# Query units of two attentions in a PSUM bank of their own, score banks turned by tile

## What was changed

A unit goes to bank 5 (BANK_U) in both attentions and waits for the reader of the unit before it. A score tile's bank is chosen by the tile's number k, not by the slot's, so units don't advance the ring; a tile waits for the reader of the tile `ring` tiles back. The very first unit waits also for the last use of bank 5 in the projection. The order of the instructions on each engine stays, and so does the work.

```diff
--- before.py
+++ after.py
@@ -41,7 +41,7 @@
 RMS_EPS = 1e-6
 MAGIC = 12582912.0
 BIG = 3.0e38
-BANK_T, BANK_O, BANK_Y = 4, 6, 7
+BANK_T, BANK_U, BANK_O, BANK_Y = 4, 5, 6, 7
 
 
 class Attention:
@@ -737,8 +737,8 @@
                         pe.wait_ge(s.un_lo, v - 1)
                     turn(BANK_T + v % 2, work[0], v % 2).then_inc(s.un_tp, 1)
 
-        def scores_bank(a, slot):
-            return slot % 4 if a.ring == 4 else 2 * (slot % 2)
+        def scores_bank(a, k):
+            return k % 4 if a.ring == 4 else 2 * (k % 2)
 
         def prob_ring(a, k):
             return k % (2 if a is A3 else 4)
@@ -750,19 +750,16 @@
             def slot(i, n, first, units, tail):
                 item = None if tail else a.back(i, n, units, tail)
                 if item:
-                    old = None
-                    k = n - a.ring
-                    while k >= (0 if first else -a.n) and not old:
-                        old = a.back(i, k, units, tail)
-                        k -= a.ring
-                    if old and old[1] == "tile":
-                        pe.wait_ge(reader, 16 * old[0] + old[2] + 1)
-                    elif old:
-                        pe.wait_ge(m.s.un_pre, NT * (old[0] + 1) + old[2] + 1)
-                    elif m is not None and n == 0:
+                    _, kind, k = item
+                    if kind == "unit":
+                        if first and k == 0:
+                            pe.wait_ge(m.s.un_lo, NT)
+                        pe.wait_ge(m.s.un_pre, NT * (i + 1) + k)
+                    elif not first or k >= a.ring:
+                        pe.wait_ge(reader, 16 * i + k + 1 - a.ring)
+                    elif m is not None and k == 0:
                         pe.wait_ge(m.s.un_pre, NT)
-                    bank = scores_bank(a, n)
-                    _, kind, k = item
+                    bank = scores_bank(a, k) if kind == "tile" else BANK_U
                     if kind == "tile":
                         if m is not None and k % HG == 0:
                             pe.wait_ge(m.s.un_hi, NT * i + k // HG + 1)
@@ -1210,14 +1207,14 @@
                         act.wait_ge(s.turned, 16 * i + k - 3)
                     if a is A3 and not (first and k < 2):
                         act.wait_ge(s.probs_lo, 16 * i + k - 1)
-                    bank = scores_bank(a, n)
+                    bank = scores_bank(a, k)
                     dst = s.prob[:, prob_ring(a, k), :]
                     src = dst if a is A0 else PSflat[:, bank * 512:bank * 512 + a.keys]
                     act.activation(dst, src, ACT.Exp, bias=peak[:, k % 4:k % 4 + 1], scale=scale,
                                    accum_out=total[:, k % 4:k % 4 + 1]).then_inc(s.exped, 1)
                 elif item and a is A3:
                     act.wait_ge(m.s.un_mm, NT * (i + 1) + item[2] + 1)
-                    act_squares(act, scores_bank(a, n), item[2] % 2, m.s.un_sq)
+                    act_squares(act, BANK_U, item[2] % 2, m.s.un_sq)
                 if m is not None:
                     act_convert(act, m, i, n, units and not tail)
 
@@ -1670,7 +1667,7 @@
                         dve.tensor_reduce(peak[:, k % 4:k % 4 + 1], PSflat[:, bank * 512:bank * 512 + a.keys], AX.X,
                                           ALU.max, negate=True).then_inc(s.peaked, 1)
                 elif item and a is A0:
-                    dve_unit(dve, a, m, NT * (i + 1) + item[2], item[2], bank)
+                    dve_unit(dve, a, m, NT * (i + 1) + item[2], item[2], BANK_U)
                 if not (first and n == 0) and not (tail and n >= 1):
                     prev = a.back(i, n - 1, units, tail)
                     if prev and prev[1] == "tile":
@@ -1678,7 +1675,7 @@
                         dve.wait_ge(s.exped, 16 * j + k + 1)
                         dve.reciprocal(inv[:, k % 4:k % 4 + 1], total[:, k % 4:k % 4 + 1]).then_inc(s.summed, 1)
                     elif prev and a is A3:
-                        dve_unit(dve, a, m, NT * (prev[0] + 1) + prev[2], prev[2], scores_bank(a, n - 1))
+                        dve_unit(dve, a, m, NT * (prev[0] + 1) + prev[2], prev[2], BANK_U)
                 prev = None if (first and n < 2) or (tail and n >= 2) else a.back(i, n - 2, units, tail)
                 if prev and prev[1] == "tile" and a is not A2:
                     j, _, k = prev
```

## The computation

```python
# layer 0: rope on q and k, keys = 512 of the context
q = (query @ wq).reshape(bs, sq, 32, 128).transpose((0, 2, 1, 3))
q = _apply_rope(q, 0); k = _apply_rope(k, 0)
attn = jax.nn.softmax(q @ k.T / sqrt(128) + mask, axis=-1)
out = (attn @ v) @ wo

# layer 3: keys = 512 of the context and 256 of the latents, rms norm on q and k
kv = jnp.concatenate([context, latents], axis=1)
q = rms_norm((latents @ Wq).reshape(...), q_norm_w)
k = rms_norm((kv @ Wk).reshape(...), k_norm_w)
probs = jax.nn.softmax(q @ k.T / sqrt(128), axis=-1)
out = (probs @ v) @ Wo

x = x + tanh(g_xattn[n]) * attention_n(layernorm(x))
x = x + tanh(g_ffn[n]) * ffn_n(layernorm(x))
```

## The kernel as it stood

| | |
|---|---|
| time, median of 3 | 1558.26 us |
| profiled execution, time / span | 1561.94 us / 1560.1 us |
| PE busy | 1344.1 us (86%) |
| DVE busy | 1109.5 us (71%) |
| ACT busy | 694.3 us (45%) |
| POOL busy | 729.6 us (47%) |
| first attention, 320 to 360 us: PE / DVE / ACT / POOL busy | 38.34 / 35.58 / 17.98 / 30.38 us |
| last attention, 1260 to 1300 us: PE / DVE / ACT / POOL busy | 38.20 / 33.52 / 21.41 / 28.64 us |
| granted clock of TensorE in these two | 1.00 / 1.00 |

### One profiled run, no edit

The page is one execution under the profiler, slowest core; times in us unless marked ns, Lnnn a source line. Parts: engine busy times, 40 slices in busy tenths (PEclk is TensorE's granted clock), DMA queues, the critical chain, the costliest instruction groups (busy, mean ns, idle before and its releaser), DMA issues.

```text
span 1560.1 us, 24244 instructions
## 1 busy us (share of the span) xinstructions
PE 1344.1 (86%) x7178; PEld 684.7 (44%) x7178; DVE 1109.5 (71%) x2138; ACT 694.3 (45%) x1695; POOL 729.6 (47%) x967
## 2 busy tenths in 40 slices
PE   4988899999999656678778999979999999999868
PEld 2444344444443313345555444434444444444344
DVE  4544788888888685788988433357877877877754
ACT  3221444444443232556667353345545545554321
POOL 2322767776775330034414332155756766756400
PEclk9999899999999866789999999989999999999989
DMA  6010577566665603100002000037775776777830
GB/s 244 14 54 0 102 149 147 119 140 147 143 125 115 146 7 145 71 1 1 1 1 109 27 27 27 1 75 142 142 167 123 150 162 128 155 152 135 145 61 28
DMA packets 380014, 149.31 MB, mean 96 GB/s; under 512 B 352121, under 2 KB 353785, under 8 KB 379442
## 3 DMA queue, kind: packets, MB, share of 16 engines
q1 hardware_dynamic: 378466, 147.96, 42.8%
q10 hardware_dynamic: 1488, 0.59, 0.1%
HBM read 63.58 MB, written 1.05 MB: 41 GB/s over the span
## 4 chain that ended last, share of the span: by engine, by line
PE 59%; DVE 20%; issue 10%; ACT 5%; POOL 4%; DMA 1%; DVEq 0%; ACTq 0%; POOLq 0%
PE PS L632 13%; PE PS L634 12%; PE PS L633 12%; PE PS L834 8%; PE PS L849 6%; DVE arena L1670 3%; DVE arena L1686 3%; PE PS L649 2%; PE PS L855 2%; POOL arena L1362 1%; PE PS L680 1%; DVE arena L1695 1%; POOL arena L1440 1%; PE PS L788 1%; DVE arena L1551 1%
## 5 line engine op out<-in xcount | busy, mean ns | idle before, releaser
L632 PE MATMUL PS<-arena 128*128 128x512 f16 (+6 forms) x1164 | 435.2, 376 | 67.5 <-DVE arena L1826 16.0
L633 PE MATMUL PS<-arena 128*128 128x512 f16 (+6 forms) x1164 | 434.4, 375 | 0.0
L634 PE MATMUL PS<-arena 128*128 128x512 f16 (+6 forms) x1164 | 434.3, 375 | 0.0
L1686 DVE SCALAR_TENSOR_TENSOR arena<-arena 128x512 f16<-128x512 f32 (+1 forms) x256 | 282.3, 1103 | 21.5 <-POOL arena L1440 19.8
L1435 POOL TENSOR_TENSOR arena<-arena 128x1 f32<-128x1 f32 x320 | 137.0, 428 | 254.6 <-DVE arena L1679 253.9
L1216 ACT ACTIVATE arena<-PS,arena 128x768 f32<-128x768 f32 (+1 forms) x192 | 159.1, 829 | 191.5 <-DVE arena L1670 124.9
L834 PE MATMUL PS<-arena 128*128 128x512 f16 x960 | 238.8, 381 | 6.2 <-DMA arena<-arena 5.0
L1362 POOL TENSOR_TENSOR arena<-arena 128x512 f16<-128x512 f32 (+2 forms) x144 | 184.4, 1291 | 77.3 <-ACT arena L1120 41.9
L632 PEld LDWEIGHTS PS<-arena 128*128 128x128 f16 (+3 forms) x1164 | 116.8, 100 | 219.6 <-issue 65.1
L1670 DVE TENSOR_REDUCE arena<-PS 128x1 f32<-128x768 f32 (+1 forms) x192 | 165.2, 861 | 62.2 <-PE PS L634 61.3
L1440 POOL TENSOR_SCALAR arena<-arena 128x512 f16<-128x512 f32 (+1 forms) x256 | 207.2, 809 | 0.1
(11 more groups left out here) (200 smaller groups left out, 1835.4 us busy)
## 6 DMA issues: line engine op xcount, KB each, us to landing
arena<-x_wq SPq DMA_DIRECT2D x16, 1024.0 KB, 6.0
arena<-x_wo SPq DMA_DIRECT2D x16, 1024.0 KB, 6.3
arena<-ctx SPq DMA_DIRECT2D x2, 2048.0 KB, 10.0
arena<-x_wk SPq DMA_DIRECT2D x2, 2048.0 KB, 12.3
arena<-x_wv SPq DMA_DIRECT2D x2, 2048.0 KB, 17.1
arena<-arena SPq DMA_TRANSPOSE x256, 3.7
arena<-f_up SPq DMA_DIRECT2D x1, 4096.0 KB, 13.7
arena<-f_down SPq DMA_DIRECT2D x1, 4096.0 KB, 22.9
```

The costliest lines, as they stand in the source:

```text
L632: pe.matmul(ps, lh, rh, start=first, stop=False)
L633: pe.matmul(ps, lh, rl, start=False, stop=False)
L634: return pe.matmul(ps, ll, rh, start=False, stop=last)
L1686: dve.scalar_tensor_tensor(out=m.split[:, k % 4, 1, :], in0=s.prob[:, prob_ring(a, k), :], scalar=inv[:, k % 4:k % 4 + 1], in1=m.split[:, ...
```

## Expected

TensorE was taken to lead the last attention's loop in about half the tiles, Exp and VectorE's split elsewhere. Gains of 11 plus about 2 us, less about 3, gave 10 us off 1558.3: 1548.3 us, range 1541.5 to 1555.5.

## Timing with the edit

The kernel takes 1539.57 us (median of 4 runs, 1537.08 to 1541.87) against 1558.12 us for the kernel before in the same comparison. In the file after the change, the lines behind the edit have moved up by 3: L1551 is now L1548, L1216 is L1213, L1670 is L1667.

What follows compares the result with a forecast made beforehand.

Steps and rivals of the forecast that it cites:

- The waits for the unit's read go whole: Last attention: TensorE's waits for VectorE's read of a query unit vanish, 10.5 us, 11 with the few units outside the stretch.
- a shorter pipeline refill: TensorE in the last attention: extra gain counted only at the range's lower end, 1541.5 us, with no size of its own.
- both waits whole: Last attention: all of TensorE's unit-read waits, 10.5 us, and score-tile Exp waits, 6.7 us, gone; the range's lower end.
- About 2 us for Exp waits ahead of a unit: Last attention: of TensorE's 6.7 us waiting for Exp, the part before a unit goes, about 2 us.
- About 3 us given back as longer waits for Exp: Last attention: where four tiles follow without a unit, Exp and VectorE's split set the pace, returning about 3 us.
- Nothing from the first attention: First attention: four banks, TensorE never waits for a score bank, VectorE nearly full; no gain expected.
- feared slowdown: Last attention: reduce goes ahead of unit scaling, Exp loop stretches 0.1 us per tile, about 3 us slower; chance slower 0.04.

## Afterwards

### Why the prediction was right about the main wait and short by half on the size

The main cause of the 18.5 us is one wait. In the last attention the second score tile after each query unit had to wait until VectorE had scaled that unit out of its PSUM bank, because units and tiles turned in one ring of two slots. With the change made and only this wait put back, in its old place as the last one ahead of the tile, the kernel took 1554.28 us (ratio 0.9966, 0.9953 to 0.9978), against 0.9877 with the change: 13.9 us, about three quarters of the gain. In the trace it is 2.10 us in each body of some 57, 14.7 us in the seven bodies that have units.

Two terms of the forecast failed: the size of this wait (11 us forecast, 14.7 found) and the 3 us that were to come back as longer waits for Exp (none did). Together they are 6.7 of the 8.5 us that the forecast was short. Point by point:

- "The waits for the unit's read go whole": right. Five bodies showed 15 of them, 7.8 us, and none after.
- The size of that term was too small. The forecast took 10.5 us of shown idle time over 400 us and scaled it to 11; the runs give 14.7. The idle time of TensorE starts only where the last matmul's bar ends. A bar is 0.38 us long and the next matmul starts after 0.22 us in a full stream, so each stop costs 0.16 us more than is shown: 0.60 us by the starts of the matmuls, where 0.44 were shown. Over five bodies the same work of 1401 or 1402 matmuls had 274.56 us of busy time before and 270.62 after. A third of the 12.18 us won had stood in the profile as busy time. By the starts, the four units of a body cost 0.60, 0.52, 0.95 and 0.08 us; the last of them doesn't appear as idle time at all. The prediction named "a shorter pipeline refill", but only for the lower end of its range, and gave it no time: both waits whole are 17.2 us, which already makes 1541.1 us, below the 1541.5 given. The Trainium skill, Perfetto Trace Analysis, section "Tensor Engine Instruction (MATMUL, LD_WEIGHTS)", says that the end of a matmul is estimated and not observed. This case agrees: over the five bodies the stops sized by the starts are 12.3 us fewer, where 12.18 us were won and the idle time shown fell by 8.24.
- "About 2 us for Exp waits ahead of a unit": right in size. The wait for Exp ahead of a unit, put back alone as the last wait, costs 0.33 us a body, 2.3 us in seven bodies. The timed run (1541.86 us, ratio 0.9876, 0.9846 to 0.9905) is too wide to show so little; this rests on the trace.
- "About 3 us given back as longer waits for Exp": wrong, nothing to speak of came back. Ten waits for Exp in five bodies sum to 3.8 us after. Before there were fourteen with 4.4 us, and four of those were ahead of units. The likely reason is that the Exp loop was itself late because TensorE was: VectorE's idle time for scores fell from 35.7 to 25.2 us over the five bodies, so the loop moved forward together with TensorE.
- The last body was overlooked, a term put at nothing. It has no units, but its banks were still chosen by the slot's number, so tile 7 took the bank of tile 6 and tile 11 that of tile 10, and each waited for the Exp of the tile just before. The kernel before shows two such waits, 1.7 us, and the changed kernel none; the body is 0.84 us shorter, and not 1.7, as TensorE then waits 1.0 us there for transposed probabilities to land. With only the waits of these tiles put back the body took 0.74 us longer again.
- "Nothing from the first attention": right. Its last add to X starts at 526.4 us in both traces. With all three waits of the last attention back, units still in their own bank and the first attention changed, the kernel took 1559.51 us, ratio 0.9995 (0.998 to 1.001), the time of the kernel before.
- The feared slowdown, reduce ahead of scaling and a longer Exp loop, did not occur. The reduce had stood ahead of the scaling all along. It was not the main reason why the unit's bank came free late: at a unit that cost TensorE 0.60 us, GpSimd's result for the scaling came only 0.20 us before the scaling started, and at the very first unit VectorE stood idle for it and TensorE lost 1.06 us of idle time. The way over ScalarE's squares, GpSimd's rms and VectorE's scaling, which the prediction named, is long by itself. How much the order adds at the later units of a body was not tested.

The sum by the runs is 14.7 + 2.3 + 0.84 = 17.8 us of the 18.5, and the interval of the ratio spans 4.5 us. The traces show more in the first body, which the sum takes as a body like the others: by the first unit of the second body the changed kernel is 3.7 us ahead, where a later body brings 2.44. The first unit had waited 0.76 us for Exp there, and the second tile after it 1.06 us for the scaling, and neither wait stands after the change.

The Trainium skill, Perfetto Trace Analysis, section "Matmuls", advises that independent groups turn through different PSUM banks, so that the read of one overlaps the matmuls of the next. The kernel before turned through banks too, but units and tiles shared a ring of two. The trace agrees with the reason that the page gives: 0.60 us lost where a tile had to wait for the read of the unit, none with the unit in a bank of its own.

### What to carry to other kernels

Size a wait of TensorE by the starts of the matmuls around it, against the spacing of a full stream, and not by the idle time shown; here that would have given about 15 us instead of 11 (an estimate: 2.15 us by the starts for the four units of a body, times seven). Two kinds of work with different readers should not turn in one small ring: the one with the longer way to its last reader holds up the other. Count a ring by what is put in it and not by the loop's slot, or it shrinks where a slot stays empty.

### What the runs showed of the hardware that was not expected

- What TensorE still has to do behind the wait that ends last costs time. With the read wait of the unit put back alone and the tile's fulfilled Exp wait behind it in the source, a body took 2.54 us longer than with the change (kernel 1559.08 us, ratio 0.9993), and with the read wait as the last one 2.10 us (1554.28 us, 0.9966): 3.1 us over seven bodies by the traces, 4.2 us by the ratios. At the second tile after a unit 0.34 us passed from the end of VectorE's scaling to the matmul in the one, 0.15 us in the other. The Exp wait ahead of the unit showed the same, 0.50 us a body against 0.33. The order in the source doesn't settle it: with all three waits back the read wait stands ahead of the fulfilled Exp wait too, yet only 0.14 us passed. There the sequencer had done the fulfilled waits before, and in the slower run they and a register instruction came behind the read wait. Which of them takes the time was not told apart.
- The granted clock of the same stage can differ between executions. In the profiled execution of the kernel before, it was 0.68 on average in 10 us of the router's stage (1530 to 1540 us), between stretches at 0.98 and 1.00. The changed kernel had 1.00 in the same stage, some 20 us earlier (1510 to 1520 us). In the 10 us ahead TensorE was busy for 7.80 us in the one and 7.41 us in the other. From the last add of the attention to the end the same work took 69.1 and 66.2 us, and 67.4 to 67.7 us in the other six runs. With the 1.65 us of the last group, one profiled pair can overstate or hide a change of this size by 4.5 us.
